# Moving residual loads and stores to the sync engine's queue, and running the first W2 tile by quarters over eight banks

### What does this kernel compute?

```python
mod = (_silu(L0_c) @ L0_wmod).reshape(L0_c.shape[0], 6, 1, -1)
sa, ca, ga, sb, cb, gb = (mod[:, 0], mod[:, 1], mod[:, 2], mod[:, 3], mod[:, 4], mod[:, 5])
ga = (2 * (ga >= 0) - 1) * jnp.maximum(jnp.abs(ga), 0.25)
gb = (2 * (gb >= 0) - 1) * jnp.maximum(jnp.abs(gb), 0.25)
h = _layernorm(x, axis=-1) * (1 + ca) + sa
# retention: per head, scores = q k^T / sqrt(128), decayed by gamma^(i-j) for i >= j, then @ v, group norm
x = x + ga * (silu(h @ W_G) * retention(h, Wq, Wk, Wv) @ W_O)
h = _layernorm(x, axis=-1) * (1 + cb) + sb
hidden = h @ W1 + b1
imag = w_imag * jnp.sin(theta + hidden * 0.1)
act = relu(hidden + (jnp.cos(theta) * w_real + jnp.sin(theta) * w_imag) * imag * 0.1)
x = x + gb * (act @ W2 + b2)
```

### What does the change do?

The loads and stores of the residual blocks leave GpSimd's program and go into SyncE's. SyncE now issues its stream through `refill`, which waits for the items of a slot in order and issues the item behind each, and has the residual stores (each followed by a load) placed between these refills. GpSimd keeps only the weight loads.

In the first feed-forward tile the products with W2 take all eight banks at once: quarter 1 and then quarter 0 of the contraction go into all eight, and then quarters 2 and 3 finish them one bank after the other. The transposes for the next tile follow one block later than before, and the last two come after the last block. The other tiles keep their order; their wait for `act` is now per quarter.

```diff
--- before.py
+++ after.py
@@ -55,16 +55,17 @@
 
 
 def stream_table():
-    slot, use, prev = [], [], []
+    slot, use, behind = [], [], {}
     count, last = [0] * 4, [None] * 4
     for i in range(len(STREAM)):
         s = i % 4 if i < N4 else (i - N4) % 2
         slot.append(s)
         use.append(count[s])
-        prev.append(last[s])
+        if last[s] is not None:
+            behind[last[s]] = i
         count[s] += 1
         last[s] = i
-    return slot, use, prev
+    return slot, use, behind
 
 
 def vg_kind(t, j):
@@ -111,10 +112,13 @@
     for t in range(NT):
         if t > 0:
             order += [("w1", t, fk) for fk in range(32)]
-        for m in range(8):
-            order.append(("w2", t, m))
-            if t < 3:
-                order += [("hT", 5 + t, dk) for dk in ([m] if m < 6 else [6, 7] if m == 6 else [])]
+        if t == 0:
+            order += [("w2", 0, m) for m in range(8)] + [("hT", 5, dk) for dk in range(8)]
+        else:
+            for m in range(8):
+                order.append(("w2", t, m))
+                if t < 3:
+                    order += [("hT", 5 + t, dk) for dk in ([m] if m < 6 else [6, 7] if m == 6 else [])]
     table, count = {}, [0] * 8
     for i, key in enumerate(order):
         b = i % 3 if i < wide else (i - wide + 3) % 8
@@ -223,7 +227,7 @@
 
         return hbuf[tt % 2] if tt < 4 else hT0
 
-    slot_of, use_of, prev_in_slot = stream_table()
+    slot_of, use_of, behind = stream_table()
     banks, order, wide = bank_table()
     n_wide_first = set(order[wide:wide + 5])
 
@@ -296,11 +300,10 @@
 
             @blk.sync
             def _(sync):
-                for c in range(4):
-                    sync.dma_start(x0[c][:, :], X_h[c * 128:(c + 1) * 128, :]).then_inc(s_x0[c], 16)
-                for i, (kind, k) in enumerate(STREAM):
-                    if prev_in_slot[i] is not None:
-                        sync.wait_ge(s_cons, prev_in_slot[i] + 1)
+                seen = [0]
+
+                def issue(i):
+                    kind, k = STREAM[i]
                     dst = slots[slot_of[i]]
                     if kind in MODSEG:
                         src = wm_h[k * 128:(k + 1) * 128, MODSEG[kind] * 1024:(MODSEG[kind] + 1) * 1024]
@@ -321,6 +324,68 @@
                         sync.dma_start(qs[:, :, :], cst_h["qs"]).then_inc(s_c2, 16)
                         sync.dma_start(maskg[:, :, :], cst_h["maskg"]).then_inc(s_c2, 16)
 
+                def refill(key):
+
+                    while seen[0] <= ITEM[key]:
+                        i = seen[0]
+                        if i in behind:
+                            sync.wait_ge(s_cons, i + 1)
+                            issue(behind[i])
+                        seen[0] += 1
+
+                def res_load(n):
+                    e = n % 32
+                    rows, cs = slice((e // 2) * 128, (e // 2 + 1) * 128), slice((e % 2) * 512, (e % 2 + 1) * 512)
+                    if n >= 32:
+                        sync.wait_ge(s_st[e % 3], 16 * (e // 3 + 1))
+                        src = x2_h[rows, cs]
+                    else:
+                        src = X_h[rows, cs]
+                    sync.dma_start(xres[n % 3][:, :], src).then_inc(s_xl[n % 3], 16)
+
+                def res_store(n):
+                    e = n % 32
+                    rows, cs = slice((e // 2) * 128, (e // 2 + 1) * 128), slice((e % 2) * 512, (e % 2 + 1) * 512)
+                    if n < 32:
+                        wait_copied(sync, ("wo", e // 8, e % 8))
+                        dst = x2_h[rows, cs]
+                    else:
+                        sync.wait_ge(s_outr, e + 1)
+                        dst = out_h[rows, cs]
+                    sync.dma_start(dst, xres[n % 3][:, :]).then_inc(s_st[n % 3], 16)
+                    if 3 <= n + 2 < 64:
+                        sync.wait_ge(s_st[(n - 1) % 3], 16 * ((n - 1) // 3 + 1))
+                        res_load(n + 2)
+
+                for c in range(4):
+                    sync.dma_start(x0[c][:, :], X_h[c * 128:(c + 1) * 128, :]).then_inc(s_x0[c], 16)
+                for i in range(4):
+                    issue(i)
+                refill(("x", 7))
+                for n in range(3):
+                    res_load(n)
+                refill(("x", 11))
+                for g in range(8):
+                    res_store(g)
+                    if g < 4:
+                        refill(("sb", 2 * g + 1))
+                    elif g > 4:
+                        refill(("cb", 2 * (g - 5) + 1))
+                refill(("x", 15))
+                for g in range(8):
+                    res_store(8 + g)
+                    refill(("gb", g))
+                refill(("x2", 3))
+                for g in range(16):
+                    res_store(16 + g)
+                for t in range(NT):
+                    if t < 3:
+                        refill(("x2", 4 * t + 7))
+                    for m in range(8):
+                        res_store(32 + 8 * t + m)
+                for i in range(3):
+                    sync.wait_ge(s_st[i], 16 * len(range(i, 64, 3)))
+
 
             @blk.gpsimd
             def _(gpsimd):
@@ -341,45 +406,15 @@
                         gpsimd.dma_start(w2[q][:, f, :], W2_h[fk * 128:(fk + 1) * 128, :]
                                          ).then_inc(s_w2[q], 16)
 
-                def res_load(n):
-                    e = n % 32
-                    rows, cs = slice((e // 2) * 128, (e // 2 + 1) * 128), slice((e % 2) * 512, (e % 2 + 1) * 512)
-                    if n >= 32:
-                        gpsimd.wait_ge(s_st[e % 3], 16 * (e // 3 + 1))
-                        src = x2_h[rows, cs]
-                    else:
-                        src = X_h[rows, cs]
-                    gpsimd.dma_start(xres[n % 3][:, :], src).then_inc(s_xl[n % 3], 16)
-
-                def res_store(n):
-                    e = n % 32
-                    rows, cs = slice((e // 2) * 128, (e // 2 + 1) * 128), slice((e % 2) * 512, (e % 2 + 1) * 512)
-                    if n < 32:
-                        wait_copied(gpsimd, ("wo", e // 8, e % 8))
-                        dst = x2_h[rows, cs]
-                    else:
-                        gpsimd.wait_ge(s_outr, e + 1)
-                        dst = out_h[rows, cs]
-                    gpsimd.dma_start(dst, xres[n % 3][:, :]).then_inc(s_st[n % 3], 16)
-                    if 3 <= n + 2 < 64:
-                        gpsimd.wait_ge(s_st[(n - 1) % 3], 16 * ((n - 1) // 3 + 1))
-                        res_load(n + 2)
-
                 attn_weight(wg, Wg_h, s_w["wg"])
                 gpsimd.wait_ge(s_cons, ITEM[("sa", 7)] + 1)
                 attn_weight(wq, Wq_h, s_w["wq"])
                 gpsimd.wait_ge(s_cons, ITEM[("ca", 7)] + 1)
                 attn_weight(wk, Wk_h, s_w["wk"])
-                for n in range(3):
-                    res_load(n)
-                for n in range(16):
-                    res_store(n)
                 wait_full(gpsimd, ("vg", 3, 7))
                 w1_quarter(0)
                 wait_full(gpsimd, ("vg", 3, 15))
                 w1_quarter(1)
-                for n in range(16, 24):
-                    res_store(n)
                 wait_full(gpsimd, ("q", 31))
                 w1_quarter(2)
                 wait_full(gpsimd, ("k", 31))
@@ -388,15 +423,9 @@
                 w2_quarter(1)
                 gpsimd.wait_ge(s_gated, 32)
                 w2_quarter(0)
-                for n in range(24, 32):
-                    res_store(n)
                 wait_full(gpsimd, ("wo", 3, 7))
                 w2_quarter(2)
                 w2_quarter(3)
-                for n in range(32, 64):
-                    res_store(n)
-                for i in range(3):
-                    gpsimd.wait_ge(s_st[i], 16 * len(range(i, 64, 3)))
 
 
             @blk.tensor
@@ -555,6 +584,14 @@
                         gated_T(n0 + 6)
                     elif j == 9:
                         gated_T(n0 + 7)
+
+                def w2_part(p, m, fks, first, last):
+                    c, half = m // 2, m % 2
+                    for fk in fks:
+                        mm = tensor.matmul(p[:, :], act[:, fk, c * 128:(c + 1) * 128],
+                                           w2[fk // 8][:, fk % 8, half * 512:(half + 1) * 512],
+                                           start=(first and fk == fks[0]), stop=(last and fk == fks[-1]))
+                    return mm
 
                 tensor.wait_ge(s_c, 64)
                 for dk in range(3):
@@ -616,21 +653,34 @@
                                 tensor.wait_ge(s_ktm, 32)
                                 tensor.wait_ge(s_m3, 32)
                                 tensor.wait_ge(s_gated, 32)
-                    for m in range(8):
-                        c, half = m // 2, m % 2
-                        p = take(("w2", t, m))
-                        for fk in range(32):
-                            if t == 0 and m == 0 and fk % 8 == 0:
```

(38 more changed lines are left out.)

### What did one profiled run look like?

One profiled execution on the slowest core, in us unless ns is written; L12 is line 12 of the kernel. 1 busy time (PEld: TensorE's weight loads), 2 busy tenths in 40 slices (PEclk: granted clock), 3 DMA queues, 4 the chain that ended last, 5 costly groups with the idle time before them and its releaser, 6 DMA issues.

```text
span 978.6 us, 13992 instructions; the slowest of 8 cores (959.9 to 978.6 us)
## 1 busy us (share of the span) xinstructions
PE 813.2 (83%) x4408; PEld 397.0 (41%) x4408; DVE 528.4 (54%) x984; ACT 311.1 (32%) x722; POOL 119.0 (12%) x220
## 2 busy tenths in 40 slices
PE   0118877998879989978838959999999999999993
PEld 0113434454434544444313424444444444444441
DVE  2748498548853883456616712378326762377331
ACT  0103355544643664446401400243003420133000
POOL 1120000001101111213403301100110001100010
PEclk9999999999999999989978979999999999999997
DMA  8799652356543524943995942202121012100111
GB/s 209 198 251 247 196 185 91 90 160 189 145 132 101 136 94 91 192 127 73 160 172 168 191 99 72 80 1 87 47 83 44 12 33 85 65 22 1 44 65 43
DMA packets 37815, 109.61 MB, mean 112 GB/s; under 512 B 5360, under 2 KB 5616, under 8 KB 37744
## 3 DMA queue, kind: packets, MB, share of 16 engines
q0 software_dynamic: 22912, 56.64, 26.5%
q1 hardware_dynamic: 14256, 51.91, 17.4%
q10 hardware_dynamic: 576, 0.17, 0.1%
HBM read 114.99 MB, written 16.78 MB: 135 GB/s over the span
## 4 chain that ended last, share of the span: by engine, by line
PE 61%; DMA 15%; DVE 12%; issue 6%; ACT 4%; POOL 1%; DVEq 0%; ACTq 0%; POOLq 0%; SPq 0%
PE pb L627 22%; PE pb L608 19%; PE pb L468 6%; PE pb L457 5%; DMA xres<-L_attn_X 5%; PE pb L538 3%; DMA w2q<-L_ffn_W 3%; DMA slot<-L_wmod 3%; DMA slot<-L_attn_X 2%; ACT junk L671 2%; DVE gated L954 2%; DMA ones_sb<-ones 2%; DVE chain L937 1%; DVE acc L874 1%; PE pb L424 1%
## 5 line engine op out<-in xcount | busy, mean ns | idle before, releaser
L608 PE MATMUL pb<-hT,w1q 128*128 128x512 bf16 x1024 | 227.0, 383 | 24.5 <-DVE xres L966 20.6
L627 PE MATMUL pb<-w2q,act 128*128 128x512 bf16 x1024 | 227.9, 382 | 10.7 <-DMA w2q<-L_ffn_W 10.7
L608 PEld LDWEIGHTS pb<-hT,w1q 128*128 128x128 bf16 x1024 | 100.5, 99 | 147.0 <-issue 29.9
L627 PEld LDWEIGHTS pb<-w2q,act 128*128 128x128 bf16 x1024 | 99.9, 98 | 128.4 <-issue 14.0
L780 ACT ACTIVATE u<-pb,be_c 128x512 bf16<-128x512 f32 x128 | 87.7, 687 | 178.1 <-PE pb L608 171.9
L1093 DVE SCALAR_TENSOR_TENSOR t<-u,ap_c,pb 128x512 f32<-128x512 bf16 x128 | 95.5, 746 | 42.8 <-ACT u L780 41.0
L1108 DVE TENSOR_TENSOR t<-pb,gb 128x512 f32<-128x512 f32 x32 | 22.1, 692 | 163.5 <-PE pb L627 163.5
L644 ACT ACTIVATE hT<-pb,sb_c,cb_c 128x512 bf16<-128x512 f32 x32 | 24.5, 774 | 146.0 <-PE pb L424 145.8
L1097 DVE TENSOR_SCALAR act<-t,vecs_sb 128x512 bf16<-128x512 f32 x128 | 62.4, 487 | 14.1 <-DVE t L1093 0.5
L468 PE MATMUL pb<-hT,wk 128*128 128x512 bf16 x256 | 61.9, 386 | 6.8 <-DVE xres L966 6.2
L468 PE MATMUL pb<-hT,wq 128*128 128x512 bf16 x256 | 61.5, 384 | 4.6 <-DVE qring L909 1.5
(11 more groups left out here) (118 smaller groups left out, 853.1 us busy)
## 6 DMA issues: line engine op xcount, KB each, us to landing
slot<-L_wmod SPq DMA_DIRECT2D x48, 512.0 KB, 6.6
xres<-L_attn_X POOLq DMA_DIRECT2D x32, 256.0 KB, 4.6
x_scratch<-xres POOLq DMA_DIRECT2D x32, 256.0 KB, 3.0
slot<-x_scratch SPq DMA_DIRECT2D x16, 512.0 KB, 6.8
w1q<-L_ffn_W POOLq DMA_DIRECT2D x32, 256.0 KB, 16.4
w2q<-L_ffn_W POOLq DMA_DIRECT2D x32, 256.0 KB, 26.5
xres<-x_scratch POOLq DMA_DIRECT2D x32, 256.0 KB, 3.1
OUT<-xres POOLq DMA_DIRECT2D x32, 256.0 KB, 2.3
```

Source lines behind the costliest of these rows:

```text
L608: mm = tensor.matmul(p[:, :], w1[q][:, dk, f * 128:(f + 1) * 128], hT0[:, dk, :], start=(dk == 0), stop=(dk == 7))
L627: mm = tensor.matmul(p[:, :], act[:, fk, c * 128:(c + 1) * 128], w2[fk // 8][:, fk % 8, half * 512:(half + 1) * 512], start=(fk == 0), sto ...
```

### How long did it take before?

| what | value |
|---|---|
| median of 3 runs | 978.98 us (977.69 to 979.08) |
| profiled execution, its own time | 980.15 us |
| its span on the slowest core (core 2) | 978.6 us |
| spans of the 8 cores | 959.9 to 978.6 us |
| TensorE busy | 813.2 us (83%) |
| VectorE / ScalarE / GpSimd busy | 528.4 / 311.1 / 119.0 us |
| mean granted clock, core 2 | 0.967 |
| DMA share, TensorE busy, 485 to 518 us | 1.03, 12.77 us of 33 us |
| DMA share, TensorE busy, 563 to 574 us | 0.93, 0.33 us of 11 us |
| first sine on a bank (ScalarE), mean | 687 ns |
| VectorE pass that frees the bank, mean | 746 ns |

### Did it help?

Run time went down by 3.1%.

| | before | after |
|---|---|---|
| median | 979.03 us | 947.59 us |
| ratio, with its 95% interval | | 0.9689 (0.966 to 0.9718) |
| spans of the cores, profiled execution | 959.9 to 978.6 us | 933.5 to 946.0 us |
| mean span of the 8 cores | 972.2 us | 940.8 us |

The account below looks back on a forecast made before the run. TensorE bounds the kernel but starves on GpSimd's transfers: 37.5 us of waits plus 5 us of slow clock gained, less about 1.7, 1 and 5 us, net about 34 us; 945 us predicted, range 933 to 959.

Parts of the forecast that it names:

- main cause: First feed-forward tile and projections: residual loads queue behind W2 loads on GpSimd; moving them removes most of 20.6 and 6.2 us.
- The wait for W2: First W2 tile: quarters 2 and 3 issued some 20 us earlier, quarters 1 and 0 cover 27.6 us; 10.7 us go entirely.
- the wait for all eight banks: First W2 tile, a cost: taking all eight banks waits for the last sine and the VectorE pass behind it, about 1.7 us.
- 5 us of slow clock: TensorE behind the three waits: half-rate clock costs 1.7 us after each, a further gain of 5 us.
- The rival of the forecast: Sync-queue loads also held about 27 us, stream refills stuck behind stores; about 1,005 us; chance of slower 0.03.
- the 5 us that the forecast had for the three buffers: Stage full of weight loads: store and load take 4 us per block against TensorE's 3.46; some 5 us lost over eight blocks.

### Why was the prediction right, and which of its terms were off?

The forecast was 945 us (933 to 959) and the kernel took 947.59 us, from 979.03. The main cause was named rightly; the sum came out near because two misses cancelled.

**Main cause: residual blocks no longer queue behind weight loads.** In the kernel before, one residual load of 256 KB took 27.47 us because GpSimd had put 4 MB of W2 into the same queue, the last of it 14 us earlier; TensorE waited 20.6 us for it on the slowest core (19.1 on the mean of the cores), and 6.2 us (3.5) for another such load in the projections. On the sync engine's queue the load in the same place took 9.46 us, with the DMA engines as full as before (share 1.01 against 1.03), and the waits fell to 5.4 us and about nothing. With the residual moved alone the kernel took 950.25 us, some 29 of the 31 us. On the mean of the cores its span is 31.9 us shorter: 17.3 us in the stretch with the residual waits, 4.4 us behind it, 1.0 us ahead of it, and 9.3 us at the end of the program, which has another cause (below). With the change in place and only six of its 64 residual loads put back behind W2, the first of them took 25.02 us, the wait rose to 14.3 us on the mean and the time to 955.49 us. That GpSimd's queue is slow whatever stands in it does not hold: with W2 issued after these blocks instead of ahead of them, their transfers on the same queue took a median 3.1 us, with the DMA engines half full, and the wait in the feed-forward tile was gone. But that kernel took 980.26 us, since W2 then ended as late as ever (574.4 us against 573.7). Of the kernels that were run, only those with two queues had both early: with the residual moved alone W2 ended at 553.2 us.

Of arbitration the Trainium skill says, in "DMA: Bandwidth & Descriptors" (section "SWDGE vs HWDGE vs iDMA"), that GpSimd's transfers and the sync engine's feed different internal queues of each DMA engine, between which the engine takes turns. By that a residual block shares the engines with the weights and does not wait for all of them; the traces agree, with 9.46 us against 25.02 and 27.47 us. The same page of the Trainium skill, in its section "Issuing engines are not separate DMA queues", says that issuing from several engines at once saves only issue time; for one small load behind a backlog the runs differ, and they decide.

**The wait for W2.** The forecast had its 10.7 us go entirely, and they went. The new order removes them: with it alone, the residual still on GpSimd, no wait for W2 was left, with the residual moved alone 6.4 us on the mean of the cores. But the forecast priced the wait for all eight banks at one sine and one VectorE pass, 1.7 us, and that wait measured 3.4 us on the slowest core and 4.0 on the mean. VectorE was late by then: it had waited for a scratch load of 8.82 us that normalises the next tile, and was still working off its passes at 545.79 us, 0.35 us before TensorE started. By the code the old order would hide such a lag, since its first matmuls need one bank and the first `act` only, while the new one takes every bank at once; no run isolates this. And the new wait has a slow clock behind it: 160 matmuls took 36.38 us where 1.73 us for eight makes 34.6, with a granted clock of 0.94 in that stretch. The order alone, with the residual left on GpSimd, took 973.28 us where the kernel before took 979.25 in the same comparison, 6.0 us less. On top of the moved residual it was worth 2.7 us by the medians, with intervals that overlap.

**The step that failed: the waits were taken from the slowest core, the slow clock behind them was taken to go with them, and the sum ended with the last wait of TensorE.** In the kernel before the slowest core has the longest waits: 20.6 + 6.2 + 10.7 = 37.5 us there, 24.4 us on the fastest core, 19.1 + 3.5 + 9.5 = 32.1 us on the mean. In the changed kernel another thing makes the slowest core: it reaches its first residual add at 215.4 us where the mean is 207.2, and its waits are no longer than the others'. On the mean 5.4 + 4.0 + 0.7 = 10.1 us of waits are left, so 22.0 us went; the stretch between the first and the last residual add and the one from there to the last store became 17.0 + 6.1 = 23.1 us shorter. That leaves about 1 us where the forecast had 5 us of slow clock to win. Most of the slow clock stayed, because the waits that are left bring it too: on core 7 eight matmuls behind a residual wait of 3.3 us took 3.57 us instead of 1.73. Estimated as TensorE's busy time times the share of the clock that was not granted, in slices of 2 us, the loss between 310 and 620 us was 8.3 us on the mean of the cores before and is 6.4 us after. So the terms that the forecast summed to 34 us (34.8 by its own figures) brought 23.

**What it left out: the end.** From the issue of the last store to the end of the span the kernel before needs 11.7 us, and the changed kernel 2.4, on all cores. With a wait added to the changed kernel, by which GpSimd also waits for the last stores without issuing any, that stretch is 9.7 us and the kernel took 953.08 us. With the last store issued by GpSimd as well it is 9.9 us, and 957.62 us. So 7.3 of the 9.3 us come from GpSimd's program lasting until the last store has landed; about 2 us stay open. The sync engine waits for the last stores in the changed kernel too, at 2.4 us; a late wait on another engine was not run. In the changed kernel GpSimd issues nothing after the W2 loads, near 527 us. The chain of waits could not tell: it ends with the last store, and the us behind it carry no instruction. What GpSimd does in them the trace does not show.

The rival of the forecast, that loads on the sync queue would also be held about 27 us or block the stream behind them (1,005 us), fell: between 480 and 560 us the residual transfers landed in 2.8 to 9.7 us, a median of 7.1. That left 5.4 us of wait, close to the 5 us that the forecast had for the three buffers, but its terms were not met: it took 256 KB to land in about 5 us beside the weights, where the first load took 9.46 us, and a turn of 4 us per block, where a store and a load of 7.57 and 6.16 us for a round of three blocks make 4.6. That this term fits is in part luck.

### What carries over to other kernels?

Small transfers that the next product waits for belong on another queue than large weight loads: what counted here is how much stood ahead in the queue, and reordering within one queue only moved the wait from the residual to W2. Before a wait is priced, take it from all cores, since the profile of the slowest core can show the longest waits and not the typical ones. Waits that are shortened but not removed can keep their slow clock. And look at the span behind the last store: an engine that only waits there can set the end, as GpSimd did here.

### What did the runs show of the hardware that was not expected?

- A late end of GpSimd's program costs time: a final wait on GpSimd that moves no data made the stretch behind the last store 9.7 us instead of 2.4, on each of the eight cores.
- Behind the wait of 3.4 us for the eight banks TensorE ran part of the time at the lower of its two clock levels (granted clock 0.94 from 535 to 563 us on the slowest core, about 1.8 us lost). In the stretch of the residual waits, the longest of them 2.0 us, the granted clock was 1.00 on that core; on core 7, with a residual wait of 3.3 us, it was 0.60 from 505 to 510 us.
- With the residual ahead of W2 in GpSimd's queue, the last W2 load was issued 15.5 us earlier and landed no earlier (574.4 against 573.7 us).
